# Table loads, dense steps and the order of one round in a graph-attention kernel

## What was changed

In `schedule()` alone the order of items is changed; no instruction is added or taken out. The load of a chunk's tables moves from behind `E` 2 of the round before to the head of that round. The softmax phases of a group start in the round before, ahead of the fourth dense step, and take twelve slots in place of thirteen. The first dense step stands ahead of `P` 0 (weights and scan), z and the products of the chunk before (`E` 4 and 5) stand at `P` 3, `E` 4 ahead of it, and the logits (`E` 6) stand behind the third dense step and no longer behind the fourth.

```diff
-        if i >= 2 and ((i - 2) % GC == GC - 1 and i - 2 < CHUNKS or i - 2 == CHUNKS - 1):
-            g = (i - 2) // GC
-            mid = [[("M", g, 1), ("M", g, 2)], [], [("M", g, 3), ("M", g, 4)], [], [("M", g, 5), ("M", g, 6)],
-                   [("M", g, 7)], [("M", g, 8)], [], [("M", g, 9), ("M", g, 10)], [], [("M", g, 11), ("M", g, 12)], [],
-                   [("M", g, 13), ("T", g * GC)]]
...
         last = p - 1
-        q(0)
-        dense(); after(); q(11, last)
+        if 0 <= p + 1 < CHUNKS and (p + 1) % GC:
+            order.append(("T", p + 1))
+        dense(); q(0); after(); q(11, last)
         q(1); e(0); after(); q(12, last)
-        q(2); q(3); e(4, z); q(4)
-        dense(); after(); q(13, last); e(5, z)
+        q(2); e(4, z); q(3); q(4); e(5, z)
+        dense(); after(); q(13, last)
         e(1); after(); q(5)
-        dense(); after(); q(6)
+        dense(); e(6, z); after(); q(6)
         if (i + 1) % GC == 0 and (i + 1) // GC <= GROUPS:
             order.append(("M", (i + 1) // GC - 1, 0))
         e(2); after()
-        if 0 <= p + 1 < CHUNKS and (p + 1) % GC:
-            order.append(("T", p + 1))
+        if 0 <= z < CHUNKS and (z % GC == GC - 1 or z == CHUNKS - 1):
+            g = z // GC
+            mid = [[("M", g, 1), ("M", g, 2)], [],
+                   [("M", g, 3), ("M", g, 4)], [], [("M", g, 5), ("M", g, 6)], [], [("M", g, 7)], [("M", g, 8)],
+                   [("M", g, 9), ("M", g, 10)], [], [("M", g, 11), ("M", g, 12)], [("M", g, 13), ("T", g * GC)]]
         dense(); after(); q(7); q(8); q(9)
-        e(6, z)
         e(3); after(); q(10)
```

## What the kernel has to compute

```python
ZU = jnp.einsum('nd,kdr->knr', Z, U)
zs, zd = ZU[:, src, :], ZU[:, dst, :]
logits = (zs * zd).sum(-1) / scale
alpha = segment_softmax(logits, dst)          # per head
agg = segment_sum(alpha[..., None] * zs, dst)
ssa = jnp.einsum('k,knr,kdr->nd', w, agg, U)
Z_half = (1.0 - C) * Z + C * ssa
DZ = Z_half @ Dmat.T
residual = Z_half - DZ @ Dmat
grad_step = Z_half + ETA * (residual @ Dmat)
y = relu(grad_step - ETA * LAM)
out = layernorm(x + y)
```

## Where the time went without the edit

| | before |
|---|---|
| time, median of 3 runs | 1818.39 us (1815.89 to 1819.07) |
| profiled execution, its own time | 1812.93 us |
| its span | 1811.1 us |
| PE busy | 1457.9 us, 80% |
| DVE busy | 1035.8 us, 57% |
| ACT busy | 915.5 us, 51% |
| POOL busy | 626.8 us, 35% |
| mean granted TensorE clock | 0.893 |
| HBM traffic | 191 GB/s over the span |
| chain of waits: PE, DMA, DVE, queue of SyncE | 52%, 19%, 12%, 11% |
| of it: DMA `BC<-tab` (L487) | 17% |
| PE idle ahead of L732 (49 chunks) | 282.6 us, released by DVE `agg` |
| DVE idle ahead of L1143 (49 chunks) | 343.2 us, released by DMA `BC<-tab` |

### Its profile

How to read it: one execution, slowest core, us unless ns; L and a number is a source line. 1 busy time by engine, 2 the same in 40 slices (tenths; PEclk the granted TensorE clock), 3 DMA queues, 4 the chain that set the end, 5 groups by cost and what they waited for, 6 DMA issues and landing times.

```text
span 1811.1 us, 25053 instructions
## 1 busy us (share of the span) xinstructions
PE 1457.9 (80%) x8036; PEld 1187.3 (66%) x8036; DVE 1035.8 (57%) x3446; ACT 915.5 (51%) x1867; POOL 626.8 (35%) x667
## 2 busy tenths in 40 slices
PE   4799888878877787779777877877676689999994
PEld 3588766656656665567556655666455568888884
DVE  7565546545546556456455555465465557777774
ACT  1277554445435544355345444444343357777774
POOL 6176313222332233223322331330344442434424
PEclk7899988889888988898889888898887789999997
DMA  3087544455445544554554544553657678888876
GB/s 145 23 297 249 193 149 160 145 176 173 143 153 172 171 155 144 167 173 129 168 167 140 174 156 140 168 170 113 228 179 244 222 253 286 296 294 298 277 261 251
DMA packets 93677, 344.18 MB, mean 190 GB/s; under 512 B 16875, under 2 KB 39490, under 8 KB 68502
## 3 DMA queue, kind: packets, MB, share of 16 engines
q1 hardware_dynamic: 59706, 248.04, 40.0%
q0 software_dynamic: 33840, 94.54, 16.7%
HBM read 195.69 MB, written 149.84 MB: 191 GB/s over the span
## 4 chain that ended last, share of the span: by engine, by line
PE 52%; DMA 19%; DVE 12%; SPq 11%; issue 3%; ACT 2%; POOL 0%; DVEq 0%; ACTq 0%; POOLq 0%
PE bank L682 27%; DMA BC<-tab 17%; SPq L487 9%; PE bank L707 8%; PE bank L672 7%; PE bank L732 5%; DVE part_sum L1151 4%; PE bank L698 2%; DVE Zst L1143 2%; DMA tab<-ABC 1%; ACT xs L834 1%; DVE agg L1156 1%; PE bank L770 1%; DVE carry L1154 1%; SPq L473 1%
## 5 line engine op out<-in xcount | busy, mean ns | idle before, releaser
L682 PE MATMUL bank<-Md,xT 128*128 128x256 f32 x3136 | 753.9, 384 | 9.2 <-ACT xT L821 5.3
L682 PEld LDWEIGHTS bank<-Md,xT 128*128 128x128 f32 x3136 | 573.3, 193 | 75.2 <-ACT xT L821 7.9
L594 POOL DMA_INDIRECT XD<-in_x,dst_idx x196 | 185.9, 949 | 700.3 <-DMA outc<-XD 652.5
L834 ACT ACTIVATE xs<-xs,nmr,rstd 128x256 f32<-128x256 f32 x624 | 359.7, 592 | 83.2 <-DVE nmr L1051 83.2
L1027 DVE SCALAR_TENSOR_TENSOR xs<-bank,xs 128x512 f32<-128x512 f32 x312 | 213.7, 685 | 302.9 <-PE bank L682 302.6
L821 ACT ACTIVATE xT<-bank 128x512 f32<-128x512 f32 x392 | 231.1, 589 | 197.1 <-PE bank L672 196.6
L732 PE MATMUL bank<-G,agg 64*128 64x256 f32 x392 | 98.9, 653 | 282.6 <-DVE agg L1156 282.6
L732 PEld LDWEIGHTS bank<-G,agg 64*128 64x128 f32 x392 | 56.1, 309 | 310.3 <-DVE agg L1156 302.2
L847 ACT ACTIVATE Zst<-bank 128x512 f32<-128x512 f32 x49 | 29.3, 597 | 431.5 <-PE bank L707 431.5
L1143 DVE TENSOR_TENSOR Zst<-BC,Zst 128x512 f32<-128x512 f32 x49 | 33.9, 692 | 343.2 <-DMA BC<-tab 343.2
L587 POOL DMA_INDIRECT XS<-in_x,src_idx x196 | 185.9, 948 | 112.0 <-issue 55.4
(11 more groups left out here) (175 smaller groups left out, 1529.8 us busy)
## 6 DMA issues: line engine op xcount, KB each, us to landing
xs<-in_x SPq DMA_DIRECT2D x78, 1024.0 KB, 6.8
out<-xs SPq DMA_DIRECT2D x78, 1024.0 KB, 5.1
xdT<-in_x SPq DMA_DIRECT2D x20, 1024.0 KB, 6.8
outc<-XD SPq DMA_DIRECT2D x39, 512.0 KB, 5.5
XS<-outc POOLq DMA_DIRECT2D x39, 512.0 KB, 7.2
out<-xdT SPq DMA_DIRECT2D x19, 1024.0 KB, 9.0
BC<-tab SPq DMA_DIRECT2D x196, 64.0 KB
Ac<-tab SPq DMA_DIRECT2D x98, 64.0 KB
```

Source lines behind the costliest of these rows:

```text
L594: pool.indirect_dma_start(out=XD[:, r, u, :], out_offset=None, in_=x[:, :], in_offset=bass.IndirectOffsetOnAxis(ap=dst_idx[:, t:t + 1], ax ...
L682: mm = pe.matmul(ps[Y_BANK[y % NY]][:, u * D:(u + 1) * D], xT[n % XT][:, u, h, :], Md[:, h, :], start=h == 0, stop=h == HALVES - 1)
L834: act.activation(v, v, ACT.Identity, bias=nmr[par][:, t:t + 1], scale=rstd[par][:, t:t + 1]).then_inc(normed, 1)
```

## On the chip

New time over old: 0.8404, so faster.

| | before | after |
|---|---|---|
| time, median (4 runs each) | 1818.46 us (1815.89 to 1819.07) | 1531.17 us (1520.99 to 1555.23) |
| ratio | | 0.8404, 95% interval 0.8357 to 0.845 |
| profiled execution, its span | 1811.1 us | 1553.4 us |
| PE busy | 1457.9 us | 1369.3 us |
| mean granted TensorE clock | 0.893 | 0.945 |

The profile after is of the longest of the four runs (1555.23 us), a slow one that the ratio leaves out (the other three have a median of 1528.06 us), so its stretch behind the last matmuls is longer than in the median run.

A forecast was written before the change was run, and what follows sets the result against it. TensorE was taken to set the pace in the rounds, and GpSimd's scatter to end the kernel. The sum was 1818 - 350 (stalls, half clock) + 30 (scatter 20, softmax and DMA 10), about 1498 us; predicted 1495, between 1455 and 1565.

The forecast's parts named there:

- this stall and this remedy: TensorE's idle before the matmuls of the sums, 282.6 us over 49 chunks; tables issued some 20 us earlier should remove nearly all.
- 1818 - 350 + 10: Dense path: 350 us less for stalls and half clock, 10 us more for denser softmax slots and a busier DMA.
- the scatter at the end: GpSimd's scatter after the last gather should become what ends the kernel, some 20 us later.
- 283 us of idle time: TensorE's stalls in the rounds, waiting for agg: nearly all of the 283 us should go.
- 68 us of half clock: Granted clock of 0.50 behind each stall: should go as well, about 1.4 us a round, 68 us in all.
- the dense work beside the scatter shrink by 85 us: The last eight rounds, beside GpSimd's scatter, shrink by about 85 us, against its slack of 66.8 us.
- the work that covers the scan: In each round, about 6 us of TensorE's work (gradient of rows, one transposed half, z) beside VectorE's 4.9 us.
- The way to a slower kernel: Tables still late behind 1 MB loads; the residual ahead of agg adds 1.6 us to 49 stalls: 1895 us; chance slower 0.03.

## Looking back

### Why the prediction was right, and where its terms were off

**The main cause.** The gain is the removal of one stall in each round, in which TensorE stood idle until late softmax tables had landed and VectorE had scanned them. Loading the tables a round earlier, with nothing else changed, took the kernel from 1815.5 to 1560.8 us, 255 us where the whole change gains 287; with everything changed except that, it took 1743.3 us. The early tables alone took 217 of the 283 us of waiting for the scan's result, and 87.5 us of busy time that the half clock had cost. The prediction named this stall and this remedy, and its range, 1455 to 1565 us, holds the measured 1531. Its sum was 1498 us, 33 us too low: some 14 us of that are the dense path (1492.5 us with part of the scatter left out, where 1818 - 350 + 10 makes 1478), and some 19 us the scatter at the end (39 where it took 20).

**Idle time and clock.** The prediction took 283 us of idle time and 68 us of half clock off the dense path, 350 in all. TensorE's last matmuls start 324 us earlier (1784.5 to 1460.4). The busy time of TensorE fell by 88.6 us (1457.9 to 1369.3) for the same instructions, so the faster clock gave 89 us and not 68, and idle time fell by the other 235. The half clock shows where TensorE had stood idle: after a stall of 5.1 us the granted clock was 0.50 for 5.7 us, that is 1.2 of 2.4 GHz, and the eight matmuls of the sums took 2.08 us; unstalled they took 1.13. The Trainium skill, page "TensorE: Matmul & The Clock Gate", part 1 on the clock gate, says that the array's clock is gated to half after idleness and released by activity; this trace agrees.

**Some 48 us of idle time stayed that the prediction had removed (283 less 235).** The term "nearly all of the 283 us of stalls should go" was right for that wait (13.6 us are left), but other waits came, which the prediction had put at nothing: 30.1 us for gathered rows, and 12.9 us for the softmax where there had been 5.3. The first comes from the softmax having been moved ahead of the store of normed rows in SyncE's queue: that store now waits there for the table write to land, and goes out 9.2 us after its rows are ready. With the softmax back at its old place, and 12 of 49 chunks' scatters left out, these waits were gone, but the first chunk of each group had late tables again (54.7 us of waiting for the scan's result), and the time was 1497.4 us, against 1492.5 us with only the 12 scatters left out. Moving the softmax was worth 5 us, an exchange of one wait for another.

**The end of the kernel.** The prediction said that the scatter would become what ends it, some 20 us behind the dense path. The step was right, its size too small, and its working partly luck. With 12 of 49 chunks' scatters left out, the kernel took 1492.5 us, 38.6 less (some 32 less by the ratios to the kernel before). The prediction had the dense work beside the scatter shrink by 85 us, against 67 us of slack, and left the scatter's own length as it was. From GpSimd's first fetch to TensorE's last matmuls it was 513.1 us before and 443.1 after, 70 us less: with a scatter of the same length it would have ended only some 3 us behind the dense path. But the scatter itself grew. Its first 39 chunks took 418 us before (1271.4 to 1689.8 us, 10.7 a chunk), 459 us with the tables alone moved early (11.8 a chunk), and 478 us in the profiled run after (1017.3 to 1495.2 us, 12.3 a chunk), which is 24 us longer than the median run. So 3 us and a scatter some 40 us longer account for the 32 to 39.

Why the chunks take longer is shown only in part. DMA share in the last rounds rose from 0.64 (1255 to 1460 us before) to 0.79 (1017 to 1150 us after). The Trainium skill, page "DMA: Bandwidth & Descriptors", section "Issuing engines are not separate DMA queues", says that transfers started by SyncE and GpSimd end up on the same 16 engines and interleave. That fits these rounds, where scatters and block transfers share the engines. It doesn't explain everything: in the dense stretch behind them the share was 0.85 in both kernels, at 289 and 286 GB/s, and a chunk took 12.6 us after where it took 11.6 before; with the tables alone moved early it took 11.8 at 0.87, which suggests that most of that last difference belongs to the long profiled run. Why is open. The spread of the four times hints that the scatter's length also varies from run to run: 34 us in the kernel after, 3 us with the scatter taken off its end.

**The order of z.** The prediction counted z among the work that covers the scan, with 4.9 us of VectorE's work against 6 us of TensorE's. With z put back behind the sums (and 12 chunks' scatters left out), TensorE waited 0.9 us in every round, and the kernel took 16 us more. With only the tables moved, the scan came ahead of the dense residual and was in time without z. So z between the two parts of the gradient isn't a cause of the gain by itself: it makes up for the dense step that the change puts ahead of the scan. What the new order in the round is worth as a whole can be read from where TensorE's last matmuls start: at 1480.6 us with the tables alone moved early, at 1466.0 with the order of dense steps, z and logits changed as well (12 scatters left out), and at 1462.1 with the early softmax on top. That is some 15 us for the order and 4 for the softmax, beside 304 for the tables; the parts of the order were not separated further.

**The way to a slower kernel.** It assumed that the tables would still be late behind loads of 1 MB in the same queue. In the kernel after two of 49 chunks waited for their tables, 5.5 us in all: here a lead of a round was enough.

### What to carry to other kernels

Where a wait recurs in each round, ask first whether its transfer is issued late; issuing it earlier gave 255 us here, while everything else in the change, work put beside the wait above all, gave 72 without it. Before moving a wait for a landing write into an in-order queue, look at which stores stand behind it and whose buffers they free. And when a stage is shortened, add up what another engine still has to do in parallel with it: its slack (here 67 us) is all that the stage can give up before that engine sets the end, and that engine's own work can grow meanwhile (here from 10.7 to 11.8 us a chunk).

### What had not been expected of the hardware

- SyncE's issue of a chunk's six table loads took 4.2 us in the kernel before (L487: 828.06 to 832.23 us), at a DMA share of 0.68, but 9.1 us in the kernel after (L485: 699.72 to 708.85 us), at a share of 0.87, behind the loads of another chunk, a block's load and two stores, all issued in the 5 us before. Which of these made it longer was not tested.
- A wait of 1.35 us for `agg` in the last rounds left TensorE's clock up: the matmuls behind it took 1.13 us. One of 6.1 us left them at 2.08 us. In between, the length of the wait alone didn't decide: with all but the early tables, a wait of 3.12 us left 2.08 us (808.22 us) and one of 4.35 us left 1.14 (489.28 us).
- A delay in one place went with a shorter wait in another: with z put back behind the sums TensorE waited 32 us more for the scan's result and 15 us less for gathered rows.
